# Linear attention with a routed expert layer: four sequences of attention between routing and experts in place of two, eleven gather buffers in place of eight

## The diff under test

Four sequences of attention, in place of two, come before the experts, and twelve, in place of fourteen, behind them. Two of the four still read their rows from buffers of their own, the others from the pair `xc`. The gather buffers are eleven: four in `xr`, one laid over buffers of the routing, six in `W`. So five sequences, in place of four, can be gathered before `w_ready`. The weighting and adding of the first four sequences is spread over the sequences behind the experts by a new rule, `weighed_in`, at up to two sequences in one. And the sums of k v of all earlier token tiles, that TensorE made with one matmul for each pair of tiles (six a sequence), are made with one matmul for each tile (three) and two adds on VectorE, each waiting for the one before it.

```diff
-GATHERED = 8
-EARLY = 2
+GATHERED = 11
+HELD = 5
+EARLY = 4
+APART = 2
...
-        yg = [buf[:, u * TPS * TOPK * E:(u + 1) * TPS * TOPK * E] for buf in (xr, W) for u in range(GATHERED // 2)]
-        xa = [slots[:, i * SK:(i + 1) * SK] for i in range(EARLY)]
+        yg = [buf[:, u * TPS * TOPK * E:(u + 1) * TPS * TOPK * E]
+              for buf, n in ((xr, HELD - 1), (routing, 1), (W, GATHERED - HELD)) for u in range(n)]
+        xa = [slots[:, i * SK:(i + 1) * SK] for i in range(APART)]
...
+        def weighed_in(s):
+
+            k = 2 * (s - EARLY)
+            return range(max(min(k - 1, s - 1), 0), min(k + 1, s))
+
         def finished_in(s):
 
-            return {EARLY + 1: (0,), EARLY + 2: (1, 2)}.get(s, (s - 2,) if s > EARLY + 2 else ())
+            return weighed_in(s - 1)
...
-                if s == GATHERED // 2:
+                if s == HELD:
                     pool.wait_ge(w_ready, TILES)
...
-                if s == EARLY:
-                    weigh(0)
-                if s == EARLY + 1:
-                    weigh(1)
-                if s > EARLY + 1:
-                    weigh(s - 1)
+                for j in weighed_in(s)[:1]:
+                    weigh(j)
...
-                if s == EARLY + 1:
-                    weigh(2)
+                for j in weighed_in(s)[1:]:
+                    weigh(j)
...
                 for i in range(TPS - 1):
-                    for j in range(i + 1):
-                        m = pe.matmul(QB[:, i * OV:(i + 1) * OV], kf[u][:, j * P:(j + 1) * P], vx[u][:, j, 0:OV],
-                                      start=(j == 0), stop=(j == i))
+                    m = pe.matmul(QB[:, i * OV:(i + 1) * OV], kf[u][:, i * P:(i + 1) * P], vx[u][:, i, 0:OV],
+                                  start=True, stop=True)
                 m.then_inc(s_done, 1)
...
-            sequence(0, 0, False, True)
-            sequence(1, 1, True, False)
-            project_out(1, 1)
+            for s in range(EARLY):
+                sequence(s, s % 2, s > 0, s < EARLY - 1)
+            project_out(EARLY - 1, (EARLY - 1) % 2)
             pe.wait_ge(fin_first, EARLY)
...
                 dve.wait_ge(s_done, s + 1)
                 TT(sm[u][:, :, :], QB[:, 0:(TPS - 1) * OV].rearrange("p (t c) -> p t c", c=OV),
-                   headmask.unsqueeze(1).broadcast_to([P, TPS - 1, OV]), ALU.mult).then_inc(sm_ready, 1)
+                   headmask.unsqueeze(1).broadcast_to([P, TPS - 1, OV]), ALU.mult).then_inc(own_ready, 1)
+                for i in range(1, TPS - 1):
+                    dve.wait_ge(own_ready, s * (TPS - 2) + i)
+                    TT(sm[u][:, i, :], sm[u][:, i, :], sm[u][:, i - 1, :], ALU.add
+                       ).then_inc(own_ready if i < TPS - 2 else sm_ready, 1)
```

More of the change, by code:

```diff
@@ L109, in build, with part_of_routing @@
         CUTS = (0, T // XLOADS, T)
-        stat = sb("stat", [P, T, 6])
-        ln = sb("ln", [P, 5, T])
+        routing = sb("routing", [P, TPS * TOPK * E])
+        ROUTING = [0]
+        def part_of_routing(width):
+            ROUTING[0] += width
+            return routing[:, ROUTING[0] - width:ROUTING[0]]
+        stat = part_of_routing(T * 6).rearrange("p (t c) -> p t c", c=6)
+        ln = part_of_routing(5 * T).rearrange("p (c t) -> p c t", c=5)
         nw = sb("nw", [P, 2, T])
@@ L116, in build @@
         xn = pair("xn", [P, L])
-        gl = pair("gate", [P, TPS, NE])
+        gl = [part_of_routing(TPS * NE).rearrange("p (t n) -> p t n", t=TPS) for u in range(SLOTS)]
         v8 = pair("v8", [P, TPS, 8])
         i8 = pair("i8", [P, TPS, 8], U32)
-        ex = pair("ex", [P, TPS, NE + TOPK])
-        ez = pair("ez", [P, TPS, NE + TOPK])
+        ex, ez = ([part_of_routing(TPS * (NE + TOPK)).rearrange("p (t n) -> p t n", t=TPS) for u in range(SLOTS)]
+                  for _ in range(2))
         ek = pair("ek", [P, 2, TPS * TOPK])
@@ L127, in build @@
         s4 = pair("s4", [P, 2, TPS])
-        comb1 = pair("comb1", [P, TPS, NE])
-        comb = pair("comb", [P, TPS, NE])
+        comb1, comb = ([part_of_routing(TPS * NE).rearrange("p (t n) -> p t n", t=TPS) for u in range(SLOTS)]
+                       for _ in range(2))
         msum = sb("msum", [P, NE])
@@ L205, in build @@
         comb_loaded = [sem(f"comb_loaded{u}") for u in range(2)]
-        xa_loaded = [sem(f"xa_loaded{i}") for i in range(EARLY)]
+        xa_loaded = [sem(f"xa_loaded{i}") for i in range(APART)]
         yg_loaded = [sem(f"yg_loaded{v}") for v in range(GATHERED)]
@@ L209, in build @@
         v_ready, qf_ready, kf_ready, kv_ready = sems("v_ready qf_ready kf_ready kv_ready")
+        (own_ready,) = sems("own_ready")
         s_done, sm_ready, kc_done, kcs_ready, pk_ready = sems("s_done sm_ready kc_done kcs_ready pk_ready")
@@ L311, in _ @@
                     store_xc(i * 2 + u, u)
-            for s in range(EARLY):
+            for s in range(APART):
                 sp.wait_ge(spilled[s % 2], 16 * (s // 2 + 2))
@@ L324, in load_xn @@
             def load_xn(s, u):
-                if s >= EARLY + SLOTS:
+                if s >= APART + SLOTS:
                     sp.wait_ge(kvp_done, s - 1)
@@ L340, in _ @@
                 sp.wait_ge(spilled[u], 16 * (SEQS // 2 + 1))
-            for s in range(EARLY, EARLY + SLOTS):
+            for s in range(APART, APART + SLOTS):
                 load_xn(s, s % 2)
@@ L362, in _ @@
             LAG = 2
+            for s in range(APART + SLOTS, EARLY + 2):
+                load_xn(s, s % 2)
+                if s <= EARLY:
+                    load_combine(s, s % 2)
             sp.wait_ge(cs_done, EARLY * HALVES)
@@ L374, in _ @@
             for s in range(SEQS):
-                if s == 2:
+                if s == EARLY:
                     for i in range(BODIES - LAG, BODIES):
                         move(None, (GROUPS - 1, i))
-                    load_xn(4, 0)
-                if s > 2 and s + 1 < SEQS:
+                    for t in range(max(APART + SLOTS, EARLY + 2), EARLY + 3):
+                        load_xn(t, t % 2)
+                if s > APART and s >= EARLY and s + 1 < SEQS:
                     load_combine(s + 1, (s + 1) % 2)
-                if s >= 2 and s + 3 < SEQS:
+                if s >= EARLY and s + 3 < SEQS:
                     load_xn(s + 3, (s + 3) % 2)
@@ L534, in _ @@
             kv_features(0, 0)
[L535 to L546, removed]
+            for s in range(EARLY):
+                k_sums(s, s % 2)
+                if s < EARLY - 1:
+                    q_features(s + 1)
+                repeat_reciprocals(s)
+                if s < EARLY - 1:
+                    kv_features(s + 1, (s + 1) % 2)
+                denominators_T(s)
+                if s == 0:
+                    act.wait_ge(w_loaded, 16)
+                    act.wait_ge(c_loaded, 48)
+                    w1 = W[:].rearrange("p (n c) -> p n c", n=NE)[:, :, 0:2 * FF]
+                    act.activation(w1, w1, ACT.Copy, scale=prm[:, P_NS:P_NS + 1]).then_inc(w1_ready, 1)
             act.wait_ge(w1_ready, 1)
@@ L679, in xn_of @@
             def xn_of(s):
-                return xa[s] if s < EARLY else xc[s % 2]
+                return xa[s] if s < APART else xc[s % 2]
             def project_q(s, u):
-                if s < EARLY:
+                if s < APART:
                     pe.wait_ge(xa_loaded[s], 16)
@@ L755, in project_out @@
             def project_out(s, u):
-                if s >= EARLY:
+                if s >= APART:
                     pe.wait_ge(comb_loaded[u], 16 * (s // 2))
@@ L1156, in _ @@
             featurize(0, 0)
[L1157 to L1160, removed]
+            for s in range(EARLY):
+                sequence(s, s % 2, s > 0, s < EARLY - 1)
+            normalise(EARLY - 1)
+            finish_first(EARLY - 1)
             def up(n, q):
```

## What the kernel has to compute

```python
def attn(x, W_qkv, W_out):                 # x: 16 sequences, 512 tokens, 128 wide; 16 heads of 8
    q, k, v = split(x @ W_qkv.T)
    q = (elu(q) + 1) * 8 ** -0.5;  k = elu(k) + 1
    # causal, in chunks, with S = sum of k v^T and Z = sum of k over all earlier tokens
    num = causal(q k^T) v + q S;   den = causal(q k^T).sum(-1) + q Z
    return (num / maximum(den, 1e-6)) @ W_out.T

def ffn(x, norm_scale, gate_w, gate_b, w1, b1, w2, b2):   # 32 experts, 4 of them for each token
    t = rmsnorm(x) * norm_scale
    vals, idx = top_k(t @ gate_w.T + gate_b, 4)
    combine = zeros.at[idx].add(softmax(vals))
    h = swiglu(t @ w1[e].T + b1[e])        # glu and linear part, both clipped at 7
    return x + sum_e combine[e] * (h @ w2[e].T + b2[e])

xn = layernorm(x)
out = x + attn(xn) + ffn(xn)
```

## Where the time went without the edit

| | |
|---|---|
| median of three runs | 815.73 us |
| profiled execution | 815.07 us, span 813.2 us |
| busy: PE, DVE, ACT, POOL | 83%, 82%, 65%, 64% |
| chain that ended last, by engine | PE 51%, POOL 31%, issue 12% |
| GpSimd: scatters, gathers (busy) | 257.2 us, 260.6 us |
| mean granted clock of TensorE | 0.972 |

### Its profile

How to read it: one execution, slowest core, us unless ns; L and a number is a source line. 1 busy time by engine, 2 the same in 40 slices (tenths; PEclk the granted TensorE clock), 3 DMA queues, 4 the chain that set the end, 5 groups by cost and what they waited for, 6 DMA issues and landing times.

```text
span 813.2 us, 18826 instructions
## 1 busy us (share of the span) xinstructions
PE 672.5 (83%) x5286; PEld 596.0 (73%) x5286; DVE 670.4 (82%) x1826; ACT 525.5 (65%) x1451; POOL 518.1 (64%) x516
## 2 busy tenths in 40 slices
PE   0425555498799999943999999979999999999996
PEld 0314434287698898842989999968888898898995
DVE  5789999676499999951999888847998888888888
ACT  2758777233588989941899999956744455444554
POOL 0177777777777777773577720067777777777750
PEclk9999999999799999985999999989999999999999
DMA  8712344661567777633677765532232233223211
GB/s 274 310 68 98 133 178 178 220 208 47 163 213 228 220 226 221 218 102 100 197 222 218 231 200 174 159 98 66 79 92 80 79 83 91 79 80 90 67 57 39
DMA packets 99232, 119.63 MB, mean 147 GB/s; under 512 B 16704, under 2 KB 84416, under 8 KB 99008
## 3 DMA queue, kind: packets, MB, share of 16 engines
q1 hardware_dynamic: 82752, 84.90, 32.9%
q0 software_dynamic: 16384, 33.59, 13.5%
HBM read 58.39 MB, written 60.03 MB: 146 GB/s over the span
## 4 chain that ended last, share of the span: by engine, by line
PE 51%; POOL 31%; issue 12%; DVE 3%; ACT 1%; DMA 1%; DVEq 0%; SPq 0%; POOLq 0%
POOL expert_rows L400 31%; PE bank L719 13%; PE ob L826 6%; PE kvb L816 5%; PE bank L819 5%; PE ob L735 4%; PE kvb L693 3%; PE bank L809 3%; PE bank L709 2%; PE bank L703 2%; PE bank L744 2%; PE bank L688 1%; PE ob L762 1%; PE ob L764 1%; PE ob L730 1%
## 5 line engine op out<-in xcount | busy, mean ns | idle before, releaser
L400 POOL DMA_INDIRECT expert_rows<-xr,sidx x256 | 257.2, 1005 | 118.0 <-issue 80.6
L418 POOL DMA_INDIRECT W<-expert_out,gidx x128 | 130.9, 1023 | 94.4 <-ACT wslot L554 55.7
L418 POOL DMA_INDIRECT xr<-expert_out,gidx x128 | 129.7, 1013 | 55.9 <-issue 38.7
L1167 DVE TENSOR_SCALAR tiles_b<-kvb,wslot 128x256 f32<-128x256 f32 x192 | 92.7, 483 | 59.5 <-PE kvb L816 59.2
L826 PEld LDWEIGHTS ob<-wslot,tiles_c 128*128 128x128 f32 x768 | 111.0, 192 | 17.0 <-DVE tiles_c L1178 3.6
L826 PE MATMUL ob<-wslot,tiles_c 128*128 128x128 f32 x768 | 118.0, 276 | 0.0
L816 PE MATMUL kvb<-tiles_a,wslot 128*128 128x256 f32 x384 | 116.6, 386 | 0.0
L819 PE MATMUL bank<-tiles_a,wslot 128*128 128x256 f32 x384 | 116.1, 384 | 0.0
L560 ACT ACTIVATE tiles_a<-bank 128x256 f32<-128x256 f32 x192 | 73.2, 382 | 55.2 <-PE bank L809 37.1
L809 PE MATMUL bank<-cst,xin 128*128 128x128 f32 x384 | 74.9, 278 | 31.6 <-DMA xin<-expert_rows 24.0
L554 ACT ACTIVATE wslot<-W 128x386 f32 x192 | 100.0, 521 | 0.3 <-issue 0.3
(11 more groups left out here) (160 smaller groups left out, 1350.9 us busy)
## 6 DMA issues: line engine op xcount, KB each, us to landing
xin<-expert_rows SPq DMA_DIRECT2D x192, 128.0 KB
expert_out<-yo SPq DMA_DIRECT2D x192, 128.0 KB
expert_rows<-zeros SPq DMA_DIRECT2D x66, 128.0 KB, 17.9
W<-weights SPq DMA_DIRECT2D x1, 6176.0 KB, 18.1
spill<-xc SPq DMA_DIRECT2D x16, 320.0 KB, 2.2
expert_rows<-xr,sidx POOLq DMA_INDIRECT x256
out<-xres SPq DMA_DIRECT2D x16, 256.0 KB
xc<-spill SPq DMA_DIRECT2D x14, 256.0 KB
```

The lines of the kernel that those rows point to most:

```text
L400: pool.indirect_dma_start(out=xs[g][:, :], out_offset=bass.IndirectOffsetOnAxis(ap=sidx[:, n:n + 1], axis=0), in_=xr[:, s * L + t * E:s * ...
L418: pool.indirect_dma_start(out=yg[s % GATHERED][:, c * E:(c + 1) * E], out_offset=None, in_=yd[s // GSEQ][:, :], in_offset=bass.IndirectOff ...
L1167: TS(glu[u], GLB[u][:, 0:FT], wslot[q][:, WROW - 2:WROW - 1], LIMIT, ALU.add, ALU.min).then_inc(glu_ready, 1)
```

## Expected

The prediction took GpSimd's scatters to bound the kernel until the second group's experts, then TensorE's attention, with gathers nearly catching up. Its sum 813.2 + 3 - 38 + 2 gave 780 us of span, 782 us of time, between 776 and 789.

## Timing with the edit

New time over old: 0.960, so faster.

The changed kernel takes 782.96 us (median of four runs, 782.59 to 783.83); the ratio to the kernel before is 0.960, with a 95% interval of 0.9585 to 0.9617. The profiled span went from 813.2 to 780.8 us. One more execution of the kernel before took 938.58 us, far from all others, and is left out of every comparison here.

A forecast was written before the change was run, and what follows sets the result against it.

The forecast's parts named there:

- the last term: End of the span: the +2 us in the sum, for gathers ending after the attention; span's end near 780 us.
- The starts of the stages: Early attention ends near 238 us; first group some 30 us later, second about 6, experts' end 1 to 4 later.
- The sequence that the prediction took off twice: Attention behind the experts: twelve sequences in place of fourteen take off 2 x 18.9 = 38 us.
- The gathers as what sets the end: Kernel's end: 176 gathers at 1.33 us each take 235 us from about 533; last rows land near 770 us.
- The new sums of k v as neutral: Each sequence: TensorE saves perhaps 0.6 us, VectorE's chained adds take about as long; little comes of it, hidden behind gathers.
- the sum 813.2 + 3 - 38 + 2: Whole span: old span, experts ending later, two sequences fewer behind them, gathers at the end; 780 us of span.
- The prediction's way to a slower kernel: Second group's experts put off by 37 us, pause unchanged, chained adds costing 0.3 us in sixteen sequences: about 820 us; slower 0.04.

## Looking back

### Why the prediction was right: the pauses, with VectorE in place of the gathers as the last term

**The main cause.** Two sequences of attention, 37.7 us of work, moved from the end of the kernel, where TensorE had no idle time (it counted 100.00 of the 100 us from 600 to 700 us), into two pauses of TensorE that had 31 us: 7.2 us before the first group of experts and 24.0 us between the groups, both spent waiting for rows that GpSimd had still to scatter. After the change the pauses are 0.8 and 0.3 us, the experts end 2.65 us later, and the span is 32.4 us shorter. With only one sequence moved instead of two, a pause of 17.9 us stayed and the kernel took 801.0 us instead of 783.0; that is one sequence, 18 us.

**The starts of the stages: right.** The prediction reasoned that the first group of experts would be put off by the whole of the early attention's growth, and the second only by what the 24 us between the groups could not take. Forecast were 238 us for the end of the early attention, 30 us of delay for the first group, 6 for the second and 1 to 4 for the end of the experts; measured were 238, 30.8, 5.3 and 2.65. In this run the second group's rows also landed 5.3 us later, as its scatters ended later, so that rows and TensorE were ready within 0.3 us of each other. In a run of the kernel with only four sequences gathered ahead of the last weights the last scatter was issued 4.5 us earlier, and the late attention began only 0.65 us earlier, so it is the delay of the first group that counted. The sequence that the prediction took off twice was read from one pair of starts, 18.96 us apart; over all thirteen intervals it is 18.85 us, so that its 38 us are 37.7. From the start of the second group to the attention behind the experts it took 2.65 us less than before (5.3 less 2.65). Part of this is the clock. The windows of the kernel before behind its two pauses, and then those of the changed kernel at the same turns (stretch, us, PE, PEld, DVE, ACT, POOL busy with their instructions, granted clock of TensorE, DMA share, GB/s):

```profile
208.00:214.00 6.00, 5.39 (x16) 3.98 (x17) 1.45 (x3) 3.53 (x7) 4.66 (x5) 0.50 0.59 177
...
379.00:385.00 6.00, 5.36 (x18) 4.65 (x19) 2.11 (x5) 2.14 (x6) 0.00 (x0) 0.50 0.67 204
```

```profile
238.00:244.00 6.00, 4.09 (x23) 3.17 (x22) 2.95 (x6) 3.96 (x9) 4.48 (x6) 1.00 0.46 139
...
385.00:391.00 6.00, 6.00 (x39) 5.46 (x40) 5.52 (x16) 4.98 (x15) 0.00 (x0) 1.00 0.79 230
```

After the pauses of 7 and 24 us TensorE was granted half of its clock (0.50, that is 1.2 of 2.4 GHz) for the first 6 us; after the short gaps of the changed kernel it kept all of it. In the kernel with three early sequences, after its pause of 17.9 us, 0.71 were granted from 382 to 388 us, and the second group took 1.3 us more than in the changed kernel. How much of the 2.65 us is the clock alone no run separates. The Trainium skill, "TensorE: Matmul & The Clock Gate", section "What's actually happening", says that an idle array falls back to 1.2 GHz and gets 2.4 GHz again after sustained work. The traces agree, with 0.50 against 1.00 at the same two turns.

**The gathers as what sets the end: wrong, though near.** The prediction took 1.33 us for each gather, put the last rows at 770 us, and let the gathers set the end with 2 us beyond the attention. In the profiled run they took 1.31 us each, the last was issued at 762.4 us, and the last weighting started at 768.5 us, directly behind ScalarE's copy of the reciprocals, the operation ahead of it in ScalarE's program. In the kernel with only four sequences gathered ahead of the last weights, in place of five, rows were there 2.5 us after the last issue; here that would be 765 us, some 3.5 us ahead of need, and the weighting itself ended at 773.3 us, 2.0 us before VectorE came to add its rows. The margin is real but thin: in the profiled runs of the kernels shown here a gather took from 1.29 to 1.33 us, and in the kernel with the sums put back, where it took 1.33 and the gathers began 2.4 us later, the rows came late and VectorE waited 0.93 us at the end. The margin was bought by the fifth sequence gathered before the last weights are copied: with four it was gone, ScalarE waited 13.5 us at the end, and the kernel took 797.7 us. With five ahead but eight buffers in all it took 782.6 us, so the number of buffers behind that point made no difference. The Trainium skill, "Perfetto Trace Analysis", section "DMA Instruction — SWDGE (GPSIMD)", says that the profiler ends such an instruction when its descriptors are written and not when the data have moved. The trace of the kernel with four gathered ahead agrees: the weighting that waited for the last gather started at 784.97 us, 1.55 us after that instruction's end.

**The new sums of k v as neutral: right in the whole, wrong in the parts.** The change also replaced six matmuls of a sequence by three and two adds on VectorE. The prediction expected the 0.6 us that TensorE saves and the two adds to cancel in each sequence, with the rest hidden behind the gathers. They do not cancel in a sequence; it depends on what else VectorE has to do in it. The chain of waits of the changed kernel through one late sequence:

```profile
677.52 0.68 DVE xres L1146
678.20 0.61 DVE tiles_c L1103
...
678.86 2.05 PE bank L737 x16
...
691.06 1.08 PE kvb L712 x4
...
692.16 0.60 ACT oh L517
...
693.13 0.64 ACT oh L521
...
694.40 0.68 DVE xres L1146
...
695.60 0.68 DVE xres L1146
...
696.80 0.68 DVE xres L1146
697.49 0.61 DVE tiles_c L1103
...
698.14 1.94 PE bank L737 x15
```

The circle runs through all three engines: TensorE projects k and v (L712), ScalarE makes the features (L517, L521), VectorE adds expert rows (L1146) between the products, and TensorE waits for the next product (L1103). The adds of expert rows lie on it, so a late sequence takes 19.28 us in place of 18.83. In the three late sequences in which the new rule has VectorE add the rows of two sequences (eight adds in place of four, 579 to 637 us) VectorE sets the pace alone: it is busy 19.18 of the 19.28 us from 598.83 to 618.11. From 600 to 700 us TensorE is busy 95.95 us in the changed kernel (first line) and 100.00 in the kernel before:

```profile
600.00:700.00 100.00, 95.95 (x970) 84.23 (x969) 93.60 (x166) 54.94 (x161) 77.15 (x76) 1.00 0.33 89
...
600.00:700.00 100.00, 100.00 (x1020) 89.65 (x1020) 88.45 (x150) 51.85 (x151) 77.45 (x75) 1.00 0.30 83
```

Where VectorE has few or no expert rows to add (before the experts, and in the first two sequences behind them) TensorE sets the pace and the interval is shorter: 18.16 us, and 17.88 and 18.16 us. The sums alone, in the kernel before with its two early sequences, made it slower by 0.7% (820.2 against 814.4 us). In the changed kernel, with four early sequences and no pause left to swallow their saving, giving the sums back to TensorE changed nothing (782.5 against 783.0 us): the late attention started 2.4 us later and most of its sequences took 18.83 us again.

So the sum 813.2 + 3 - 38 + 2 met the span of 780.8 us with its first two terms for the reasons given. Its last, +2 for the gathers, met it by luck: the gathers ended ahead of need, and VectorE's work in the late sequences cost 2.17 us in its place. From the last sequence's first sums to the end it took 0.49 us more than before; the cause of that was not separated.

The prediction's way to a slower kernel was that the experts of the second group would be put off by the full 37 us, with the pause between the groups staying as it is. The pause did not stay: it fell from 24.0 to 0.3 us, and the second group was put off by 5.3 us.

### What to carry to other kernels

When one engine (here GpSimd with its scatters) sets the start of a stage, add up the idle time of the busiest engine in front of it, and move independent work there from the stage that this engine bounds; the gain is work moved, less the work beyond the pauses (37.7 - 31 = 6.7 us here, of which 2.65 us were left at the end of the experts). Look then at what the shortened stage was hiding: the gathers had 35 us less time behind the experts and needed one buffer more that is free before they end, while further buffers that are free only afterwards made no measurable difference. An operation moved from one engine to another was a gain here only in the sequences where the giving engine set the pace, so read the interval of the iterations of each kind, and not their mean.

### What the runs showed of the hardware that was not expected

- TensorE's clock stayed whole through gaps of 0.8 us (0.79 us of idle time before 238.93 us, granted 1.00 from 238 to 244 us), while the same start after 7.2 us of idle time was granted 0.50 from 208 to 214 us.
- In sequences with four adds of expert rows VectorE was busy 16.59 of 18.83 us (88%) in the kernel with the sums on TensorE (678.22 to 697.05 us), where TensorE was busy throughout, and 17.23 of 19.28 us (89%) in the kernel with the new sums alone (651.63 to 670.91 us), where VectorE's operations made TensorE wait. VectorE's busy share hardly told these apart; the intervals of 18.83 and 19.28 us did.
- Scatters of the same code ended at different times in different profiled runs: the last was issued at 378.7 us in the changed kernel, at 374.2 us with four gathered ahead, at 379.7 us with eight buffers, and at 377.7 us with three early sequences. In the first three, which have the new sums and the pauses filled, the late attention started within 0.65 us (543.35, 542.70 and 542.96 us).
